# A two-layer mixture-of-experts kernel: the scatters' clears replaced by waits for landings, a longer ring of result rows, and a reordered head of layer 1

## The chip, the cores and the metric

The program runs on 1 core of one Trainium2 chip. The metric is device microseconds of one launch. Engines are named as in the profile: PE multiplies matrices, DVE, ACT and POOL work on vectors, SP issues most DMAs, and POOL issues those DMAs whose rows go to addresses held in a tile (scatters).

## The reference

x has 32 sequences of 128 steps with 128 features, 4096 tokens in all. Cut to what matters:

```
def layer0(x, f, c, coeffs):           # one new row per token
    h = polynomial of degree 2 in (f, c, x) with 3x3x3 coefficients, elementwise
    probs = softmax((h @ Wg + bg) / 5); take the two largest, renormalised
    return sum over the 2 chosen experts e of gate_e * (gelu(h @ W1[e] + b1[e]) @ W2[e] + b2[e])
x1 = x + layer0(...)
def layer1(x1, c):
    h = scan over the 128 steps: h_t = tanh(x1_t @ Wx + b + h_{t-1} @ Wh), h_0 = c
    xn = layernorm(h);  probs = softmax(xn @ gate_w.T); the two largest, renormalised
    return swiglu_shared(h) + sum over the 2 chosen of gate_e * swiglu_e(h)
out = x1 + layer1(x1, c)
```

Each layer has 8 experts with a hidden width of 256. All is float32.

## The kernel before

The tokens are taken in 8 blocks of 512. Both layers sort the work by expert, through DRAM. A token's row (128 values, its gate and its own number) is scattered to its expert's region in `regions[layer]`, once for each of the two picks. One scatter takes 128 rows: a tile and a pick. The regions are then read back in slots of 128 rows that belong to one expert each, 71 a layer. A slot goes through PE (turn, up, turn, down), ACT and DVE, and its 128 result rows are scattered to `results[layer]`, where a token finds its two parts. So POOL issues 64 scatters and 71 result scatters for each layer, 270 in all.

The stages, in order of time:

- First stage (to about 133 us). Layer 0's rows and router, in groups of 1, 2, 2, 2 and 1 blocks. `scatter0(g)` (L518) issues a group's 8 or 16 scatters through `send` (L508). Two row buffers are used in turn, so ACT's `copy_z` (L590) of groups 2 to 4 waits until the scatters of the group two before it have landed.
- Slots of layer 0 (about 110 to 228). SP's `slot_rows` (L391) loads 65 KB a slot into a ring of 18 places; after the last slot of the first table a landing wait and more rows follow. PE, ACT and DVE have a `slots0` each. DVE's `gate_result` (L1035) writes the result into the ring `y_row` of `OUT_RING` = 12 rows, and waits before that until the result 12 before has landed. `send_result` (L543) scatters it. `FIRST_X1_AT` = 63 is the result behind which DVE adds up block 0's input of the recurrence (`add_one(0)`, `sum_x1(0)`), which needs the load of parts that SP makes when the first 47 results have landed; PE turns it at slot `FIRST_TURN_AT` = 72.
- Recurrence (about 228 to 338). 128 steps in 8 bodies (`stream_body`, L674, L1096, L1527): PE multiplies the state, ACT does the tanh, and the step after needs it. Between the steps stands other work of the block before: its shared expert, its router (`variance1`, `logits1`, `choose`, `multiply`, `gates`, `positions`) and the scatters of its rows, `scatter1(m)` (L528), 8 a block. The inverse standard deviation of a block is a power on POOL, `inv_std` (L539), and DVE's `logits1` waits for it. A body of DVE is in program order, so the second `multiply`, for which PE waits at the last step of the body, stands behind `logits1` and `choose`. `scatter_step(m)` (L109) is the step for which scatter m waits, and `VAR_STEP` says which scatters stand before a block's `inv_std` in POOL's order. `ONE_AT` says in which body DVE's `add_one(n)` stands; it waits for the load of block n's parts.
- Slots of layer 1 (about 338 to 492). Four slots of the last block's shared expert, then 71. They begin with a table of 40 slots, made by `sum_table(2)` and `write_table(2)`, for which the scatters of blocks 0 to 5 must have landed. The last two blocks' 16 scatters are issued between the results (`SCATTER_AT`): block 6's eight before result 0, block 7's one before each of results 8 to 15. The last block's router is spread over the first slots of DVE.
- End. When result 54 has landed SP loads the parts of blocks 0 to 5 (six loads of 512 KB), and after result 70 those of blocks 6 and 7; DVE adds them and the output is stored. DVE's `add_parts` for blocks 0 to 2 stands behind results 61, 64 and 67.

POOL's order is written out by hand at the end of its block (L550 to L572). In front of each scatter of the first stage, each result and each scatter of the last 16, `rest()` (L502) clears a tile of 128 x 256 values that nobody reads, and waits for its end. `send` waits, in layer 1 only, until the scatter of the tile before, with the same pick, has landed, which is the one two ahead in POOL's order. These are the two ways in which POOL is kept from issuing scatters back to back:

```
if layer and t:
    pool.wait_ge(scattered[layer][q][k], 16 * sent)
```

## Time and profile before

| | us |
|---|---|
| median of 3 runs | 504.58 (502.69 to 506.09) |
| the profiled execution's own time | 504.37 |
| its span | 502.6 |
| POOL busy | 354.0 (70%), of which clears 72.3 in 222 |
| PE busy | 415.2 (83%) |
| DVE busy | 340.9 (68%) |
| ACT busy | 207.6 (41%) |

The span runs from the first to the last instruction of the profiled execution; all starts below are us from its begin. "Busy" of a scatter on POOL is the time of its instruction, not of the transfer. In a row of a timeline the bracket gives the idle time of the engine before the instruction and what ended it.

### The profile page before, as it was taken

How to read it: one execution, taken by the hardware profiler on the slowest of the kernel's cores; microseconds unless marked ns; L12 is line 12 of the kernel's file. 1: busy time of each engine (PE TensorE's matmuls, PEld its weight loads, DVE VectorE, ACT ScalarE, POOL GpSimd, SP SyncE). 2: the span in 40 equal slices, each digit the busy share in tenths (PEclk: the TensorE clock that was granted, in tenths of full speed). 3: DMA queues.
4: the chain of work that ended last, by engine and by line, in shares of the span. 5: the costliest groups of instructions: out<-in, count | busy, mean ns of one | idle time of the engine just before them, and what ended most of it. 6: DMA issues, size and time to landing. Idle time of an engine off the chain costs nothing.

```text
span 502.6 us, 10430 instructions
## 1 busy us (share of the span) xinstructions
PE 415.2 (83%) x2428; PEld 330.2 (66%) x2428; DVE 340.9 (68%) x1299; ACT 207.6 (41%) x660; POOL 354.0 (70%) x511
## 2 busy tenths in 40 slices
PE   4697876459899988989999999997986999999730
PEld 3474654446677777776777787874765877888520
DVE  4789776296567666686568777786887665676562
ACT  1121230305566555663544554443433454555310
POOL 0558888888888888788516666654767888788881
PEclk9989767576989999999999999998998999999875
DMA  5993111125523333352231111113322432331755
GB/s 154 302 331 97 41 41 42 43 67 122 123 80 92 86 86 86 110 170 75 74 89 38 45 43 38 44 32 74 88 70 64 117 94 80 86 86 53 256 164 177
DMA packets 48152, 49.80 MB, mean 99 GB/s; under 512 B 8627, under 2 KB 37246, under 8 KB 47966
## 3 DMA queue, kind: packets, MB, share of 16 engines
q1 hardware_dynamic: 38680, 30.46, 22.9%
q0 software_dynamic: 8640, 17.84, 10.7%
q10 hardware_dynamic: 774, 0.84, 0.6%
q8 instruction: 23, 0.38, 0.3%
q14 instruction: 35, 0.29, 0.2%
HBM read 27.99 MB, written 21.12 MB: 98 GB/s over the span
## 4 chain that ended last, share of the span: by engine, by line
PE 56%; issue 15%; POOL 11%; DVE 8%; DMA 6%; SPq 1%; ACT 1%; another core or an unknown queue 1%; DVEq 0%; POOLq 0%; ACTq 0%
PE banks L1265 47%; POOL regions L515 7%; PE banks L1269 6%; DMA parts<-results 3%; PE banks L1354 3%; POOL pause L505 3%; POOL results L547 1%; DMA results<-y_row,y_dest 1%; DVE y_row L1047 1%; DMA base<-in_x 1%; SPq L408 1%; DVE act_row L1143 0%; DMA regions<-parts,pos 0%; DVE y_dest L1046 0%
## 5 line engine op out<-in xcount | busy, mean ns | idle before, releaser
L547 POOL DMA_INDIRECT results<-y_row,y_dest x142 | 138.9, 978 | 44.2 <-POOL pause L505 21.2
L515 POOL DMA_INDIRECT regions<-first_w,pos x64 | 62.0, 968 | 47.2 <-ACT hT L649 27.4
L505 POOL MEMSET pause<- 128x256 f32 x222 | 72.3, 326 | 7.7 <-issue 7.4
L515 POOL DMA_INDIRECT regions<-parts,pos x64 | 64.4, 1006 | 18.0 <-POOL pause L505 18.0
L631 ACT COPY act_col<-banks 128x256 f32<-128x256 f32 x146 | 54.3, 372 | 14.3 <-PE banks L1269 10.2
L649 ACT ACTIVATE hT<-banks,pcol 128x32 f32<-128x32 f32 x128 | 36.8, 287 | 55.5 <-PE banks L1265 46.8
L708 ACT ACTIVATE silu_row<-banks 128x256 f32<-128x256 f32 x75 | 28.8, 384 | 72.2 <-PE banks L1265 47.5
L1269 PE MATMUL banks<-const_sb,act_row 128*128 128x128 f32 x292 | 57.4, 279 | 0.5 <-issue 0.5
L1269 PEld LDWEIGHTS banks<-const_sb,act_row 128*128 128x128 f32 x292 | 42.1, 145 | 19.7 <-issue 3.1
L1265 PEld LDWEIGHTS banks<-hT,wh 128*128 128x128 f32 x256 | 39.1, 188 | 23.7 <-ACT hT L649 14.6
L1265 PE MATMUL banks<-first_w,act_col 128*128 x284 | 46.5, 287 | 8.9 <-issue 4.8
L1143 DVE TENSOR_TENSOR act_row<-silu_row,banks 128x256 f32<-128x256 f32 x75 | 31.3, 419 | 29.7 <-issue 14.3
L1265 PE MATMUL banks<-hT,wh 128*128 128x32 f32 x256 | 50.3, 279 | 0.0
L1265 PE MATMUL banks<-first_w,state 128*128 x142 | 47.9, 421 | 2.1 <-issue 0.9
L1265 PEld LDWEIGHTS banks<-first_w,act_col 128*128 128x128 f32 x284 | 37.7, 193 | 14.8 <-issue 14.8
L1265 PE MATMUL banks<-wd,act_col 128*128 x284 | 44.5, 281 | 0.9 <-issue 0.9
L1265 PE MATMUL banks<-wgu_hi,state_hi 128*128 x71 | 35.8, 504 | 5.3 <-DVE act_row L1143 4.1
L625 ACT ACTIVATE act_row<-silu_row 128x256 f32<-128x256 f32 x71 | 29.6, 417 | 24.7 <-issue 12.5
L1265 PEld LDWEIGHTS banks<-wd,act_col 128*128 128x128 f32 x284 | 38.2, 196 | 1.3 <-issue 1.3
L1044 DVE TENSOR_TENSOR y_row<-banks,first_w 128x128 f32<-128x128 f32 x71 | 20.4, 287 | 26.7 <-PE banks L1265 19.5
L1265 PE MATMUL banks<-hT,sw_raw 128*128 128x256 f32 x112 | 38.0, 421 | 0.0
L1033 DVE TENSOR_TENSOR silu_row<-banks,first_w 128x256 f32<-128x256 f32 x71 | 29.7, 420 | 10.0 <-PE banks L1265 5.9
(192 smaller groups left out, 872.1 us busy)
## 6 DMA issues: line engine op xcount, KB each, us to landing
parts<-results SPq DMA_DIRECT2D x16, 512.0 KB, 4.0
hT<-regions SPq DMA_DIRECT2D x71, 65.0 KB
wgu<-regions SPq DMA_DIRECT2D x71, 65.0 KB
results<-y_row,y_dest POOLq DMA_INDIRECT x142
base<-in_x SPq DMA_DIRECT2D x12, 128.0 KB, 3.1
out<-base SPq DMA_DIRECT2D x20, 64.0 KB
regions<-const_sb SPq DMA_DIRECT2D x18, 65.0 KB
first_w<-in_L_ffn_W SPq DMA_DIRECT2D x1, 1024.0 KB, 7.5
```

What stands on the lines that cost most here:

```text
L505: pool.memset(pause[:, :], 0.0).then_inc(rested, 1)
L515: pool.indirect_dma_start(regions[layer], bass.IndirectOffsetOnAxis(ap=poss[layer][q][:, t, k:k + 1], axis=0), hrows[layer][:, q, t, k, :] ...
L547: pool.indirect_dma_start(results[layer], bass.IndirectOffsetOnAxis(ap=y_dest[:, s:s + 1], axis=0), y_row[:, s, :], None).then_inc(results ...
L625: nc.scalar.activation(act_row[:, j % ACT_RING, :], silu_row[:, j % SILU_RING, :], ACT.Gelu).then_inc(slot_act[0], 1)
L631: nc.scalar.copy(act_col[:, j % ACT_RING, :], act_turned_ps[:, j % 2, 0:HID]).then_inc(act_copied[layer], 1)
L649: nc.scalar.activation(hT[:, hcols(n, step_col(s), B)], rnn_ps[:, p, step_col(s):step_col(s) + B], ACT.Tanh, bias=pcol[:, ROW_CB:ROW_CB + ...
L708: nc.scalar.activation(silu_row[:, q % SILU_RING, :], up_ps[:, q % 2, 0:HID], ACT.Silu).then_inc(slot_silu, 1)
L1033: dve.tensor_tensor(silu_row[:, j % SILU_RING, :], up_ps[:, j % 2, 0:HID], b1[:, bass.ds(e * HID, HID)], ALU.add).then_inc(biased, 1)
L1044: link(dve.tensor_tensor(y, result, b2[:, bass.ds(e * D, D)], ALU.add))
L1143: dve.tensor_tensor(act_row[:, q % ACT_RING, :], silu_row[:, q % SILU_RING, :], up_ps[:, q % 2, HID:2 * HID], ALU.mult).then_inc(slot_act[ ...
L1265: return nc.tensor.matmul(dst, w, v, start=start, stop=stop, **kw)
L1269: ins = nc.tensor.transpose(bank[:, t * P:(t + 1) * P], tile, ident)
```

## The change

- `rest()`, its tile and its semaphore go: no clears at all.
- `send` waits in both layers: each scatter behind the first two of a group or block waits for the landing of the same pick's scatter of the tile before.
- `send_result` waits, from result 2 on, for the landing of the result two before (`IN_FLIGHT` = 2), ahead of the wait for its row. The landings are counted on 12 semaphores (`OUT_MARKS`) as before.
- The ring of result rows has 24 places, and `gate_result` waits for the result 24 before.
- `add_one(0)` and `sum_x1(0)` stand behind result 66, in the last results of DVE's `slots0`, and PE turns block 0 at slot 74.
- `inv_std(0)` stands between results 68 and 69 of layer 0, and no longer behind result 70.
- `add_one` of blocks 5, 6 and 7 stands in bodies 2, 3 and 4, and no longer all in body 1.
- The last eight scatters of the recurrence (block 5's) wait for steps 113 to 123 where it was 115 to 128. Two more of them come before `inv_std(6)`.
- The table of layer 1's first 40 slots is made in DVE's body 7, between the second `multiply` and `gates`. It was split over the first two slots.
- `inv_std(7)` stands behind four of block 6's scatters. It was before them.

```diff
--- before.py
+++ after.py
@@ -77,7 +77,7 @@
 ROW = D + 2
 PAD_ROWS = E * REGION
 PAD_DEST = 1.0e6
-ROWS_RING, OUT_RING = 18, 12
+ROWS_RING, OUT_RING, OUT_MARKS = 18, 24, 12
 AHEAD, ACT_LAG, DOWN_LAG = 3, (3, 2), (5, 4)
 STATE_RING, SILU_RING, ACT_RING = 4, 3, 4
 
@@ -103,12 +103,13 @@
 
 
 VAR_STEP = 5
-ONE_AT = {0: (1,), 1: (4,)}, {0: (2, 3), 1: (5, 6, 7)}
+ONE_AT = {0: (1,), 1: (4,)}, {0: (2, 3), 2: (5,), 3: (6,), 4: (7,)}
 
 
 def scatter_step(m):
 
-    return min(2 * STEPS + 3 + 2 * m, STEPS * NB)
+    last = m - (SPLIT - 1) * NT * TOPK
+    return 2 * STEPS + 3 + 2 * m if last < 0 else STEPS * (NB - 1) + 1 + 3 * last // 2
 
 
 POST_AT = {"logits": 3, "one": 4, "two": 5, "gates": 8, "rows": 9, "ranks": 11, "blocks": 14, "slots": 16}
@@ -131,7 +132,8 @@
     return [r for r in rows if r < LAYER_SLOTS[1]]
 
 
-FIRST_X1_AT, FIRST_TURN_AT = 63, ALL_SLOTS + 1
+FIRST_X1_AT, FIRST_TURN_AT = 66, ALL_SLOTS + 3
+FIRST_STD_AT = 69
 HELD_ROWS = ALL_SLOTS // ROWS_RING * ROWS_RING + -(-BLK // ROW)
 
 
@@ -139,7 +141,8 @@
 FIRST_OUT = 2
 
 
-PAUSE = 256
+LAST_STD_BEHIND = 4
+IN_FLIGHT = 2
 
 
 def b_use(n):
@@ -299,7 +302,7 @@
         rt.update({k: sb("rt_" + k, [P, GT, E + 1]) for k in ("d", "th", "num", "den", "e")})
         rs = {k: sb("rs_" + k, [P, GT]) for k in ("m1", "s1", "s2", "sum", "top", "den", "inv")}
         picks = rt["pick0"], rt["pick1"]
-        unused, pause = sb("unused", [P, 1]), sb("pause", [P, PAUSE])
+        unused = sb("unused", [P, 1])
         stats, moments = sb("stats", [P, NT, 6]), sb("moments", [P, NT, 2])
         var, rstd = sb("var", [P, NT]), sb("rstd", [P, NT])
         hrows = [hrow0, hrow1]
@@ -341,12 +344,12 @@
             sem(s) for s in ("x1_ready", "x1_turned", "x1_copied", "rnn_ready", "h_done", "b_ready", "b_free", "var_ready", "rstd_ready")]
         (pair_ready, silu_done, prod_done, down1_done, base_done, wgu_cast, wgu_split, high_ready, slot_silu) = [
             sem(s) for s in ("pair_ready", "silu_done", "prod_done", "down1_done", "base_done", "wgu_cast", "wgu_split", "high_ready", "slot_silu")]
-        biased, rested = sem("biased"), sem("rested")
+        biased = sem("biased")
         turned, state_ready, up_ready, slot_act, act_turned, act_copied, result_ready, y_ready = [
             by_layer(s) for s in ("turned", "state_ready", "up_ready", "slot_act", "act_turned", "act_copied", "result_ready", "y_ready")]
         one_added, summed = sem("one_added"), sem("summed")
         rows_in = [sem(f"rows_in{s}") for s in range(ROWS_RING)]
-        results_out = [sem(f"results_out{s}") for s in range(OUT_RING)]
+        results_out = [sem(f"results_out{s}") for s in range(OUT_MARKS)]
         parts1_in = [sem(f"parts1_in{n}") for n in range(NB)]
         dve_chain, scatter_go = sem("dve_chain"), sem("scatter_go")
 
@@ -411,8 +414,8 @@
 
             def results_landed(layer, count):
 
-                for s in range(OUT_RING):
-                    sp.wait_ge(results_out[s], 16 * (earlier(layer, s, OUT_RING) + ring_uses(s, OUT_RING, count)))
+                for s in range(OUT_MARKS):
+                    sp.wait_ge(results_out[s], 16 * (earlier(layer, s, OUT_MARKS) + ring_uses(s, OUT_MARKS, count)))
 
             def load_parts(n):
                 sp.dma_start(parts[:, n, :, :], result_rows[1][n]).then_inc(parts1_in[n], 16)
@@ -497,20 +500,12 @@
                     delta[:, :].unsqueeze(1).unsqueeze(1).to_broadcast([96, 4, 4, B]),
                     ALU.mult).then_inc(sfac_ready, 1)
 
-            rests = [0]
-
-            def rest():
-
-                rests[0] += 1
-                pool.memset(pause[:, :], 0.0).then_inc(rested, 1)
-                pool.wait_ge(rested, rests[0])
-
             def send(layer, n, t, k):
 
                 ring = 2 + layer
                 q = n % ring
                 sent = tiles_on(layer, q, n) + t
-                if layer and t:
+                if t:
                     pool.wait_ge(scattered[layer][q][k], 16 * sent)
                 pool.indirect_dma_start(regions[layer], bass.IndirectOffsetOnAxis(ap=poss[layer][q][:, t, k:k + 1], axis=0),
                                         hrows[layer][:, q, t, k, :], None).then_inc(scattered[layer][q][k], 16)
@@ -522,7 +517,6 @@
                 pool.sem_inc(scatter_go, 1)
                 for t in range(tiles_of(0, g)):
                     for k in range(TOPK):
-                        rest()
                         send(0, g, t, k)
 
             def scatter1(m):
@@ -542,10 +536,12 @@
 
             def send_result(layer, r):
 
-                s = r % OUT_RING
+                s, mark, sent = r % OUT_RING, r % OUT_MARKS, (r - IN_FLIGHT) % OUT_MARKS
+                if r >= IN_FLIGHT:
+                    pool.wait_ge(results_out[sent], 16 * (earlier(layer, sent, OUT_MARKS) + (r - IN_FLIGHT) // OUT_MARKS + 1))
                 pool.wait_ge(y_ready[layer], layer * SHARED_SLOTS + r + 1)
                 pool.indirect_dma_start(results[layer], bass.IndirectOffsetOnAxis(ap=y_dest[:, s:s + 1], axis=0),
-                                        y_row[:, s, :], None).then_inc(results_out[s], 16)
+                                        y_row[:, s, :], None).then_inc(results_out[mark], 16)
 
             pool.wait_ge(sfac_ready, 3)
             for n in range(1, POOL_FACTORS):
@@ -554,21 +550,22 @@
             for g in range(NG):
                 scatter0(g)
             for r in range(LAYER_SLOTS[0]):
-                rest()
+                if r == FIRST_STD_AT:
+                    inv_std(0)
                 send_result(0, r)
             m = 0
             for i in range(1, NB):
-                inv_std(i - 1)
+                if i > 1:
+                    inv_std(i - 1)
                 while m < SPLIT * NT * TOPK and scatter_step(m) < STEPS * (i + 1) + VAR_STEP:
                     scatter1(m)
                     m += 1
-            inv_std(NB - 1)
             for r in range(LAYER_SLOTS[1]):
                 for i, at in enumerate(SCATTER_AT):
                     if at == r:
-                        rest()
+                        if i == LAST_STD_BEHIND:
+                            inv_std(NB - 1)
                         scatter1(SPLIT * NT * TOPK + i)
-                rest()
                 send_result(1, r)
 
 
@@ -1037,7 +1034,8 @@
                 s, q = r % OUT_RING, layer * SHARED_SLOTS + r
                 dve.wait_ge(result_ready[layer], q + 1)
                 if r >= OUT_RING:
-                    dve.wait_ge(results_out[s], 16 * (earlier(layer, s, OUT_RING) + r // OUT_RING))
+                    mark, uses = r % OUT_MARKS, (r - OUT_RING) // OUT_MARKS + 1
+                    dve.wait_ge(results_out[mark], 16 * (earlier(layer, mark, OUT_MARKS) + uses))
                 row, y = rows[layer][:, r % ROWS_RING, :], y_row[:, s, :]
                 gate, result = row[:, D:D + 1], result_ps[:, q % 2, 0:D]
                 if layer == 0:
@@ -1060,11 +1058,11 @@
                         write_table(1)
                     if j >= lag:
                         gate_result(0, j - lag, experts[k - lag])
-                    if j - lag == FIRST_X1_AT:
+                for j in range(LAYER_SLOTS[0] - lag, LAYER_SLOTS[0]):
+                    gate_result(0, j, experts[k - (LAYER_SLOTS[0] - 1 - j)])
+                    if j == FIRST_X1_AT:
                         add_one(0)
                         sum_x1(0)
-                for j in range(LAYER_SLOTS[0] - lag, LAYER_SLOTS[0]):
-                    gate_result(0, j, experts[k - (LAYER_SLOTS[0] - 1 - j)])
 
             def add_one(n):
 
@@ -1115,6 +1113,8 @@
                     logits1(i - 1)
                     choose(1, i - 1)
                     multiply(i - 1, 1)
+                    if i == NB - 1:
+                        make_table(2)
                     gates(1, i - 1, (i - 1) % 3)
                 for n in ONE_AT[1].get(i, ()):
                     add_one(n)
@@ -1159,14 +1159,12 @@
 
             def slots1():
                 lag, last = DOWN_LAG[1], NB - 1
-                sum_table(2)
                 for q in range(SHARED_SLOTS + LAYER_SLOTS[1]):
                     if q == POST_AT["ranks"]:
                         positions(1, last, last % 3)
                         find_ends(3)
                     multiply_slot(q)
                     if q == 1:
-                        write_table(2)
                         add_shared(last - 1, (last - 1) % 2)
                     if q == 2:
                         variance1(last, last % 2)
```

## Rows read from the trace of the kernel before

**Rows 1.** The page, part 4: the chain that ended last, by engine.
```profile
PE 56%; issue 15%; POOL 11%; DVE 8%; DMA 6%; SPq 1%; ACT 1%; another core or an unknown queue 1%; DVEq 0%; POOLq 0%; ACTq 0%
```

**Rows 2.** Timeline of POOL, both stages of layer 0: start us, busy us, what, idle before it.
```profile
30.19 1.14 POOL L515 DMA_INDIRECT regions<-parts,pos  x1 [0.53 <-POOL pause L505]
...
59.08 0.33 POOL L505 MEMSET pause<- 128x256 f32 x1
59.68 0.96 POOL L515 DMA_INDIRECT regions<-parts,pos  x1 [0.28 <-POOL pause L505]
...
133.21 0.96 POOL L547 DMA_INDIRECT results<-y_row,y_dest  x1 [0.28 <-issue]
...
205.41 0.96 POOL L547 DMA_INDIRECT results<-y_row,y_dest  x1 [0.28 <-POOL pause L505]
...
223.67 0.96 POOL L547 DMA_INDIRECT results<-y_row,y_dest  x1 [0.28 <-DVE y_row L1047]
...
241.91 0.96 POOL L547 DMA_INDIRECT results<-y_row,y_dest  x1 [0.28 <-POOL pause L505]
...
246.26 1.04 POOL L541 TENSOR_TENSOR rstd<-var,const_sb 128x4 f32<-128x4 f32 x1
```

**Rows 3.** Timeline of POOL in the recurrence.
```profile
294.86 0.96 POOL L515 DMA_INDIRECT regions<-first_w,pos  x1 [0.30 <-issue]
296.64 0.95 POOL L515 DMA_INDIRECT regions<-first_w,pos  x1 [0.83 <-issue]
297.91 0.96 POOL L515 DMA_INDIRECT regions<-first_w,pos  x1 [0.32 <-ACT hT L649]
```

**Rows 4.** Timeline of POOL in the slots of layer 1.
```profile
346.14 1.04 POOL L541 TENSOR_TENSOR rstd<-var,const_sb 128x4 f32<-128x4 f32 x1 [3.97 <-DVE var L833]
...
352.62 0.98 POOL L515 DMA_INDIRECT regions<-first_w,pos  x1 [1.38 <-DMA regions<-first_w,pos]
...
356.92 0.96 POOL L515 DMA_INDIRECT regions<-first_w,pos  x1 [1.42 <-DMA regions<-first_w,pos]
...
376.84 0.97 POOL L547 DMA_INDIRECT results<-y_row,y_dest  x1 [2.45 <-DVE y_row L1047]
...
402.85 0.96 POOL L547 DMA_INDIRECT results<-y_row,y_dest  x1 [0.28 <-POOL pause L505]
...
464.92 0.96 POOL L547 DMA_INDIRECT results<-y_row,y_dest  x1 [0.28 <-POOL pause L505]
...
490.62 0.96 POOL L547 DMA_INDIRECT results<-y_row,y_dest  x1 [0.28 <-POOL pause L505]
```

**Rows 5.** The chain of waits in order of time, three stretches: start us, us, what.
```profile
93.65 2.29 DMA regions<-parts,pos
...
207.79 3.75 DMA parts<-results
...
490.62 2.23 DMA results<-y_row,y_dest
```

**Rows 6.** Timeline of DVE, two stretches.
```profile
228.36 0.29 DVE L1044 TENSOR_TENSOR y_row<-banks,first_w 128x128 f32<-128x128 f32 x1 [2.13 <-DMA results<-y_row,y_dest]
...
247.34 0.19 DVE L841 TENSOR_TENSOR rt_logit<-banks,rstd 128x32 f32<-128x32 f32 x1 [0.41 <-POOL rstd L541]
...
251.28 0.69 DVE L1087 TENSOR_TENSOR first_w<-first_w,banks 128x512 f32<-128x512 f32 x1
...
343.55 0.18 DVE L1022 CAST table<-first_w 128x40 int32<-128x40 f32 x1
```

**Rows 7.** Timeline of ACT: first tanh of blocks 0 and 2.
```profile
228.29 0.29 ACT L649 ACTIVATE hT<-banks,pcol 128x32 f32<-128x32 f32 x1 [1.63 <-PE banks L1265]
...
255.27 0.29 ACT L649 ACTIVATE hT<-banks,pcol 128x32 f32<-128x32 f32 x1 [0.50 <-PE banks L1265]
```

**Rows 8.** Two stretches; the last columns are PE's clock, DMA share and GB/s.
```profile
28.00:38.00 10.00, 9.64 (x68) 7.89 (x66) 8.08 (x26) 2.61 (x7) 7.00 (x11) 0.92 1.09 339
465.00:480.00 15.00, 11.34 (x68) 9.57 (x66) 8.82 (x31) 5.22 (x18) 12.49 (x19) 0.89 0.79 277
```

## The prediction

> **What bounds the kernel now.** I read the chain of waits first, for which engine the end hangs on. It names PE for 56% and POOL for 11% [rows 1], but it hides what paces PE. So I went to the timeline of POOL. In the first stage and in both slot stages it is an unbroken row of scatters, each clear 0.33 us, 0.28 us until the scatter starts, and 0.96 us of the scatter: 1.57 us each [rows 2]. From 30.19 to 133.21 it issues the 64 scatters of the first layer (1.61 us each), to 205.41 results 0 to 46 (72.2 us, 1.57 each), and result 68 at 241.91. PE's slots keep this pace because the output ring of 12 rows fills. The recurrence between the slot stages is different: its tanh steps go from 228.29 and block 2 begins at 255.27 [rows 7], and POOL doesn't set its pace. In the second layer POOL sends 87 scatters from 348 to 490.62 [rows 4]. So the question is POOL's pitch: 1.57 us now, and what it is when it waits for landings.
>
> **The pitch after the change.** The trace of before holds it already, since the scatters of layer 1 have always waited for the landing two ahead, and in the recurrence they have no clear. There they start 1.78 and 1.27 us after one another, in turn; over two it is 3.05 us, 1.52 each [rows 3]. POOL runs behind its steps there, so it is the landing that holds it. This is made of a landing at 2.29 us after the start, as ACT and SP see it when little else moves (2.29 and 2.23) [rows 5], and of some 0.76 until POOL starts the next. With no wait at all the pitch would be 0.96 + 0.30 = 1.26. So in quiet the change wins 0.05 us a scatter, and only the clear's place is taken by a wait.
>
> Beside other traffic the wait is dearer, and a clear isn't. After the burst of row loads at 345 the two waiting scatters start 4.30 us apart for two (352.62 to 356.92, its cause given as the landing): 2.15 each [rows 4]. With one 512 KB load of parts under way, the result sent at 223.67 let DVE go on only at 228.36, 4.69 later [rows 2, 6]; with POOL's longer restart that is some 5.4 for two, 2.7 each. Before, POOL went on at 1.57 through all of that. The ends of the unknown pitch are thus 1.26 and 2.7. I take 1.52 where the DMA engines are quiet, 2.15 in bursts of row loads and 2.7 under the six joint loads at the end, by the nearest row each.
>
> The Trainium skill, DMA: Bandwidth & Descriptors, section Anatomy of one DMA, puts the fixed cost of such a DMA at about 2.0 us, mostly the write's receipt, and its section Latency and other measured facts has the memory's latency grow from 0.2 us to 2 us at high load. The quiet landings of 2.2 to 2.3 us agree with the first and the 4.3 and 4.7 us agree with the second. By the fixed cost alone, 66 KB would land in an estimated 2.15 us everywhere, and the first rival below would be the forecast.
>
> **Part by part.** *First stage.* The first six scatters run while weights load, at a DMA share of 1.09 [rows 8]; at 2.15 instead of 1.57 they lose 3.5 us. Some 15 beside the first row loads go half-way between quiet and burst, 1.84: +4. The other 43 gain 0.05 each, -2, and the first two of each of four later groups don't wait, -0.5 a group: -2. Result 0 goes 3.5 late, at 136.7. The landing that frees the row buffer for ACT (the scatter of 93.65 [rows 5]) comes some 2 to 3 late, and PE's slots with it; that is hidden, since PE waits for POOL anyway.
>
> *Results of layer 0.* 46 results with one in ten as in a burst: 0.9 x 1.52 + 0.1 x 2.15 = 1.58, 72.9 us, +0.7: result 46 at 209.6. Then the five first loads of parts (3.75 us each and 0.4 between [rows 5]) take 21 us, in which I take 2.0 each; then 1.52. For 22 results 10.5 x 2.0 + 11.5 x 1.52 = 38.5, before 36.5: +2.0. Result 68 at 248.1.
>
> *Ring of 24 and add_one(0) at row 66.* The last gate no longer waits for result 58 but for 46, which is also what the first load of parts waits for. So the recurrence starts at 209.6 + 2.3 + 0.2 + 3.75 = 215.9 (parts there), + 1.4 (two sums) + 1.2 (two gates) + 2.1 (PE and first step) = 220.6, against 228.29 [rows 7]: 7.7 us early. What is late next is on POOL: inv_std(0) stands behind result 68. It ends at 248.1 + 0.96 + 0.3 + 1.04 = 250.4; before, DVE had it at 247.34 [rows 2, 6]. Block 1 begins at 220.6 + 13.6 and its logits are there some 5 us on, so DVE waits for it from about 239, and the second multiply behind it ends 4.6 us later (247.34 to 251.28 + 0.69 [rows 6]): 255.0. PE needs that at the last step of block 1, then 1.5 us for eight matmuls and the step. Block 2 begins at 256.5, against 255.27 [rows 7]: +1.2. The 7.7 us are given back as a stall of PE in block 1. The parts of blocks 5 to 7 come some 6 late, and are asked for one to three blocks later than before, so that costs nothing.
>
> *Recurrence.* 13.6 us a block as before, so +1.2 to its end.
>
> *Head of layer 1.* make_table(2) in block 7 brings the table from 343.55 [rows 6] to some 341; the steps of the last eight scatters, up to five earlier, are half used up by landings, and two of them now stand before inv_std(6), 1.5 us for DVE. First row load 2 early, hidden because multiply_slot(0) and positions(1, 6) stand behind the table in DVE and come 2 and 4 us late. inv_std(7) stood first on POOL (346.14 [rows 4]) and now stands behind four scatters from about 344.3: rstd at 351.5, and DVE needs it at about 349.5. That moves all slots by 2 us. Without cover this order costs up to 5.
>
> *Slots of layer 1.* Result 7 at 376.84 + 2 (it waited for DVE). Then eight scatters and eight results in turn: each waits only for its kind, four ahead, so they run at 1.26: 16 x 1.26 = 20.2, result 15 at 399.0 against 402.85 [rows 4]. 39 results at 0.85 x 1.52 + 0.15 x 2.15 = 1.61: 63.0; result 54 at 462.0 against 464.92. It releases the six loads of parts, at a DMA share of 0.79 [rows 8]: 12 us at 2.7, so 4.4 results where 7.6 went, and 11.6 at 1.52: 29.7 instead of 25.7. Result 70 at 491.7, +1.1. From there to the end is the same work.
>
> **Sum.** +1.2 + 1.1 = +2.3 us on the profiled execution's 504.37 (span 502.6 and 1.8 around it): 506.7, given as 507.0. The median of the runs before is 504.58, 0.2 above the profiled one; I don't correct for that.
>
> **Rivals.** *Landings stay quiet.* If neighbours delay the landings only where I saw it, or reads and writes hardly meet, the pitch is 1.52 all through: 132 intervals from 29.4, less 2.5, put result 68 at 228.3; then block 2 begins at 228.3 + 2.3 + 4.6 + 1.5 = 236.7, 18.6 us early, and with 2 more in the slots the time is 484. For it: 1.52 is very regular in rows 3. Against it: that stretch has little traffic. Half of it gives 494. Chance 0.25.
>
> *Row loads delay a third of the landings.* The place is the two slot stages, where SP loads 65 KB a slot. If 35 in 100 results go at 2.15, the mean is 1.74, 0.16 more for 46 + 39 results, and the time is 507 + 13.5 = 520. The kernel is slower by over 1% from about one in six in both stages on. For it: rows 4 and 6 are the only waits for landings beside traffic, and both are long. Against it: they stand in bursts. Chance 0.25.
>
> *The change doesn't do what it says:* the waits could stand where the landing has long come, and POOL would run at 1.26. The regular 1.78 of rows 3 speaks against it; it is a corner of the first rival, and it would be cut by PE.
>
> **Chances.** My forecast 0.5, from 500 to 513. About 1% is what a measurement of this kernel can tell from no change, so the same means 499.5 to 509.6. Faster is 0.22, all from the first rival; slower 0.32, of which 0.2 from the second and 0.12 from the forecast's upper part; the same 0.46. The range is 493 to 518: it takes the first rival to its half and the second nearly whole. The forecast's own range is 500 to 513.
>
> **What would show it.** Right: no clears; POOL's results 1.27 and 1.78 apart in turn in quiet; result 0 at 135 to 139 and result 68 at 246 to 250; the first tanh near 221, then a gap of some 8 us in the tanh steps at the end of block 1 with DVE waiting for rstd; only four or five results in the 12 us after the six loads. Wrong: result 68 before 240 (landings undisturbed), or a mean pitch over 1.65 between results 0 and 46 (the second rival), or block 2 beginning before 252 (the 7.7 us kept).

## The result and the profile after

The changed kernel is slower by 6.6%: 540.42 us against 505.49 us (medians of ten runs each, taken side by side), ratio 1.066, 95% interval 1.061 to 1.071. (The ratio is taken over the fast runs of both kernels, so it isn't the quotient of the two medians, which is 1.069.) The forecast was 507.0 with a range of 493 to 518. The profiled execution took 535.91 us, its span is 534.1. All of the 31.5 us by which the span grew are there when POOL issues the last result.

The page of the changed kernel, parts 1, 4 and 5 in extracts (part 5: line, engine, what, count | busy us, mean ns | idle before it and what ended most of that):

```profile
PE 432.0 (81%) x2428; PEld 343.1 (64%) x2428; DVE 337.1 (63%) x1299; ACT 205.2 (38%) x660; POOL 278.9 (52%) x289
...
PE 57%; DVE 14%; issue 12%; another core or an unknown queue 8%; POOL 3%; ACT 3%; DMA 2%; SPq 1%; DVEq 0%; POOLq 0%; ACTq 0%
...
L543 POOL DMA_INDIRECT results<-y_row,y_dest x142 | 137.0, 965 | 120.3 <-DVE y_row L1045 57.1
```

POOL is busy 278.9 us where it was 354.0, as it should be without 222 clears, and it has dropped in the chain from 11% [rows 1] to 3%. It now sits idle 120.3 us before its results, and nearly half of that is for DVE. So POOL isn't what the others wait for; they got slower. "Another core or an unknown queue" has 8%, in a program on one core: waits whose end no recorded signal explains. (Many of the signals are missing from the trace, as the last programs below show, so such a name says little.)

Timeline of POOL after (start us, busy us, what, idle before it):

```profile
45.30 0.96 POOL L510 DMA_INDIRECT regions<-parts,pos  x1 [0.32 <-DMA regions<-parts,pos]
46.57 0.96 POOL L510 DMA_INDIRECT regions<-parts,pos  x1 [0.31 <-DMA regions<-parts,pos]
...
101.62 0.96 POOL L510 DMA_INDIRECT regions<-parts,pos  x1 [9.38 <-issue]
...
137.55 0.96 POOL L543 DMA_INDIRECT results<-y_row,y_dest  x1 [1.30 <-DVE y_row L1045]
...
217.70 0.96 POOL L543 DMA_INDIRECT results<-y_row,y_dest  x1 [0.38 <-issue]
...
256.08 0.96 POOL L543 DMA_INDIRECT results<-y_row,y_dest  x1 [0.30 <-issue]
266.23 1.42 POOL L535 TENSOR_TENSOR rstd<-var,const_sb 128x4 f32<-128x4 f32 x1 [9.19 <-DVE var L830]
...
423.32 0.95 POOL L543 DMA_INDIRECT results<-y_row,y_dest  x1 [0.30 <-issue]
...
492.62 0.95 POOL L543 DMA_INDIRECT results<-y_row,y_dest  x1 [1.21 <-DVE y_row L1045]
...
522.17 0.96 POOL L543 DMA_INDIRECT results<-y_row,y_dest  x1 [0.37 <-DMA results<-y_row,y_dest]
```

These rows answer to [rows 2] and [rows 4]. Result 0 is 4.3 us late, result 46 is 12.3 late (217.70 for 205.41), result 68 14.2, result 70 of layer 1 31.5. In the first stage scatters follow each other after as little as 1.27 us, landing wait and all, and after 1.35 on the mean from 42.75 to 91.29. But between results 0 and 46 the mean is 80.15 / 46 = 1.74 us.

The recurrence moved with it. Timeline of ACT after, first tanh of blocks 0 and 2, against 228.29 in [rows 7] and 254.48 (the 255.27 there is the second step of block 2):

```profile
248.83 0.29 ACT L646 ACTIVATE hT<-banks,pcol 128x32 f32<-128x32 f32 x1 [0.43 <-PE banks L1263]
...
275.82 0.29 ACT L646 ACTIVATE hT<-banks,pcol 128x32 f32<-128x32 f32 x1 [0.83 <-PE banks L1263]
```

Why DVE is late shows best in the first stage. The ranks of a group, PE, POOL and DVE together:

```profile
59.90 0.17 DVE L912 TENSOR_TENSOR parts<-rt_e,rs_inv 128x8 f32<-128x8 f32 x1
...
61.18 3.10 PE L1263 MATMUL banks<-rt_mask,const_sb 128*128 128x56 f32 x14
...
66.75 0.96 POOL L510 DMA_INDIRECT regions<-parts,pos  x1 [0.34 <-issue]
67.79 0.23 DVE L926 TENSOR_TENSOR rt_rank<-banks,const_sb 128x64 f32<-128x64 f32 x1 [7.72 <-issue]
```

PE's last matmul of the ranks ends at 64.28, and the addition that needs only that starts at 67.79, 3.5 us later. In the kernel before, the same addition was there 0.1 us after PE's end:

```profile
58.44 1.68 PE L1265 MATMUL banks<-rt_mask,const_sb 128*128 128x56 f32 x14
...
60.22 0.23 DVE L929 TENSOR_TENSOR rt_rank<-banks,const_sb 128x64 f32<-128x64 f32 x1 [1.40 <-PE banks L1265]
```

In the slots it is the same on a smaller scale: at 165 us PE goes on unhindered, while ACT and DVE both stand still for 1.7 us and resume within 0.23 us of each other:

```profile
165.41 0.61 PE L1263 MATMUL banks<-first_w,act_col 128*128 x4
...
165.97 0.60 PE L1263 MATMUL banks<-first_w,state 128*128 x2
166.22 0.37 ACT L628 COPY act_col<-banks 128x256 f32<-128x256 f32 x1 [1.79 <-PE banks L1267]
166.45 0.29 DVE L1042 TENSOR_TENSOR y_row<-banks,first_w 128x128 f32<-128x128 f32 x1 [1.68 <-PE banks L1263]
```

So the question for the experiments: is it the clears' going, the new waits, or the moved parts that makes DVE and ACT late, and by what?

### The profile page after: what moved, and what is told of

Read it like the earlier page. It is cut to its first block, busy times and chain, and to the rows that moved or that the text cites. A ratio compares the mean times of both kernels' runs of the same rounds, so it can differ in the third digit from the quotient of the medians.

```text
span 534.1 us, 10163 instructions
## 1 busy us (share of the span) xinstructions
PE 432.0 (81%) x2428; PEld 343.1 (64%) x2428; DVE 337.1 (63%) x1299; ACT 205.2 (38%) x660; POOL 278.9 (52%) x289
## 4 chain that ended last, share of the span: by engine, by line
PE 57%; DVE 14%; issue 12%; another core or an unknown queue 8%; POOL 3%; ACT 3%; DMA 2%; SPq 1%; DVEq 0%; POOLq 0%; ACTq 0%
PE banks L1263 48%; PE banks L1267 7%; POOL results L543 2%; PE banks L1352 2%; DVE y_row L1045 1%; DMA parts<-results 1%; DVE act_row L1143 1%; DVE state_lo L1136 1%; POOL regions L510 1%; DVE stream L803 1%; DVE y_row L1042 1%; DVE stream L801 1%; DMA base<-in_x 1%; ACT act_col L628 1%
## 5 line engine op out<-in xcount | busy, mean ns | idle before, releaser
L543 POOL DMA_INDIRECT results<-y_row,y_dest x142 | 137.0, 965 | 120.3 <-DVE y_row L1045 57.1
L1263 PEld LDWEIGHTS banks<-hT,wh 128*128 128x128 f32 x256 | 41.8, 197 | 24.8 <-ACT hT L646 15.9
L1263 PEld LDWEIGHTS banks<-first_w,act_col 128*128 128x128 f32 x284 | 39.0, 199 | 15.7 <-issue 15.4
L1263 PE MATMUL banks<-wd,act_col 128*128 x284 | 45.8, 286 | 2.8 <-issue 2.1
L1030 DVE TENSOR_TENSOR silu_row<-banks,first_w 128x256 f32<-128x256 f32 x71 | 29.7, 420 | 19.4 <-issue 10.9
L1263 PEld LDWEIGHTS banks<-wd,act_col 128*128 128x128 f32 x284 | 39.3, 200 | 3.9 <-issue 3.8
L1263 PE MATMUL banks<-hT,sw_raw 128*128 128x256 f32 x112 | 40.1, 441 | 0.0
L1263 PE MATMUL banks<-parts,xpow 96*128 96x512 f32 x48 | 34.1, 870 | 1.7 <-DVE parts L782 1.7
```

Source lines behind the costliest of these rows:

```text
L543: pool.indirect_dma_start(results[layer], bass.IndirectOffsetOnAxis(ap=y_dest[:, s:s + 1], axis=0), y_row[:, s, :], None).then_inc(results ...
L1030: dve.tensor_tensor(silu_row[:, j % SILU_RING, :], up_ps[:, j % 2, 0:HID], b1[:, bass.ds(e * HID, HID)], ALU.add).then_inc(biased, 1)
L1263: return nc.tensor.matmul(dst, w, v, start=start, stop=stop, **kw)
```

## Experiments: which part of the change

The first four runs take the change apart. Chips differ a little: the kernel before took 516 to 517 us where these runs were made, and 505 where the result was. So every run stands as a ratio to the kernel before beside it, and positions from a timeline are compared up to result 68 only. (Runs that change little show result 46 and result 68 within 2 us of the kernel before, but the first tanh near 241 for 228.)

**The clears alone.**

```diff
             def rest():
-                rests[0] += 1
-                pool.memset(pause[:, :], 0.0).then_inc(rested, 1)
-                pool.wait_ge(rested, rests[0])
+                return
```

> The kernel before with the clears taken out and nothing else. Spacing theory (scatters that follow each other within 0.3 us keep DVE and ACT idle): at least 535 us, first result of layer 0 at 137 us or later. Theory of the waits (POOL's waits for landings do the harm): no slower than before, 495 to 506. Theory of the order (the moved parts do it): no slower than before.

Measured: 553.7 us, ratio 1.067 (1.056 to 1.077). The clears' going alone makes the whole loss, with no wait added and nothing moved. The trace has the clearest sign so far. Timeline of DVE in this run, at the end of the first stage:

```profile
126.89 0.18 DVE L1019 CAST table<-stream 128x32 int32<-128x32 f32 x1 [1.22 <-DVE stream L1018]
...
127.08 0.15 DVE L952 COPY counts<-banks 128x8 f32<-128x8 f32 x1
130.39 0.17 DVE L953 TENSOR_TENSOR ends<-counts,const_sb 128x8 f32<-128x8 f32 x1 [3.16 <-remote]
131.79 0.17 DVE L954 CAST table<-ends 128x8 int32<-128x8 f32 x1 [1.23 <-DVE ends L953]
```

DVE waits 1.2 us for its own signal, that of the instruction before it. In the kernel before such a step leaves no idle time worth a bracket. And the last scatter of the stage started at 126.95: some 4 us later the signals are still late. The first result starts only at 147.69, 14.5 us later than in the kernel before. This looks like a backlog and not like two instructions in each other's way.

**Clears and waits.** The changed kernel with the clears of the kernel before at their old places:

```diff
+                        rest()
                         send(0, g, t, k)
...
+                rest()
                 send_result(0, r)
...
+                        rest()
                         scatter1(SPLIT * NT * TOPK + i)
+                rest()
                 send_result(1, r)
```

> The changed kernel with a clear in front of each scatter again where the kernel before had one, the landing waits kept. Spacing theory: 500 to 508, POOL's pitch 1.57 again. Theory of the waits: 530 or more. Theory of the order: 530 or more.

Measured: 541.28 us, 1.044 (1.033 to 1.054). The spacing theory falls as it was written: with its clears back the kernel should have been as fast as before. The number fits the theory of the waits, which the run without any of them had just ruled out as the only cause. So there are two causes: the waits have a price of their own once the clears are there. Timeline of POOL in this run:

```profile
123.03 0.96 POOL L519 DMA_INDIRECT regions<-parts,pos  x1 [2.19 <-DMA regions<-parts,pos]
...
124.60 0.96 POOL L519 DMA_INDIRECT regions<-parts,pos  x1 [0.28 <-POOL pause L509]
...
126.88 0.96 POOL L519 DMA_INDIRECT regions<-parts,pos  x1 [0.99 <-DMA regions<-parts,pos]
```

Here late landings do hold POOL, which a kernel at 1.57 us cannot catch up.

**Clears, and no waits.** As before, but `send` waits in layer 1 only, `send_result` doesn't wait for landings, and the ring has 12 places again:

```diff
-                if t:
+                if layer and t:
...
-                if r >= IN_FLIGHT:
+                if False:
...
-ROWS_RING, OUT_RING, OUT_MARKS = 18, 24, 12
+ROWS_RING, OUT_RING, OUT_MARKS = 18, 12, 12
```

> The changed kernel with the clears again, without the new landing waits and with a ring of 12 result rows, so only the moved parts stay. Spacing theory: 500 to 508. Theory of the waits: 500 to 508. Theory of the order: 530 or more.

Measured: 520.38 us, 1.004 (1.000 to 1.008). The moved parts carry at most 0.8%, and the theory of the order is out.

**Clears in the first stage alone** (the changed kernel, `rest()` in `scatter0`):

> The changed kernel with clears in the first stage alone (64 of 222). Spacing theory: first result at 132 to 134 us, as before, then 1.75 us a result as in the changed kernel: about 533 us in all. Theory of the waits: first result at 137 us, the time of the changed kernel, 540.

Measured: 548.8 us, 1.059 (1.048 to 1.069). A miss: the first result came at 145.8 us, not at 132 to 134, since there the clears stand beside the new landing waits, and some 12 us go to these. The loss of the dense results came on top. The run separates less than I had meant it to.

The landing waits one at a time, in the kernel before with all its clears. First the wait in the first stage:

```diff
-                if layer and t:
+                if t:
```

> The kernel before, clears and all, with the landing wait of the first stage and nothing else. By the reading of the run with clears and waits, late landings hold POOL there: first result of layer 0 at 143 to 146 us for 133, and 1.5 to 2.5% slower in all. If that run's loss came from the results' waits: first result near 134 and within 0.5%.

Measured: 521.83 us, 1.009 (1.005 to 1.013), so 5 us lost. The first result is at 148.4 us, some 15 late, in a profiled execution that took 528.5 us, so this place may be a few us rough. The place was right, and the price half of what was expected. Layer 0's slots made nothing up: result 68 is still 15.7 us late (257.57 for 241.91). The first tanh is at 247.1 where runs that change little have 240 to 242, so most of the delay goes between result 68 and the recurrence, where these runs have time to spare. Then the results' waits:

```diff
+                if r >= 2:
+                    pool.wait_ge(results_out[sent], 16 * (earlier(layer, sent, OUT_RING) + (r - 2) // OUT_RING + 1))
                 pool.wait_ge(y_ready[layer], layer * SHARED_SLOTS + r + 1)
```

> The kernel before, clears and all, with a wait for the landing of the result two before in front of each result, and nothing else. If late landings hold POOL: 2 to 3.5% slower (the run with clears and all waits lost 4.35%, the one with the first stage's alone 0.9%), layer 0's results at 1.70 us or more. If the rest of that loss came from the moved parts: within 0.5% of before.

Measured: 536.88 us, 1.041 (1.033 to 1.048); the results of layer 0 go at 1.77 us. The same wait with 4 in flight for 2:

> As the run before it, but each result waits for the landing of the one four before. If it is the landing that holds POOL, it has come by then (four results at 1.57 are 6.3 us, and landings take up to 6): within 0.5% of before. If the wait as an instruction costs: as much slower as with two in flight.

Measured: 516.93 us, 1.002 (0.999 to 1.005). So it is the landing, not the wait as an instruction, and two in flight is too tight beside row loads, where four is free. The waits of POOL with two in flight, from result 0 to 68 (engine, line, waited for: us in total, times, longest):

```profile
POOL results L549 <- DMA results<-y_row,y_dest: 13.2, 9, 1.9
```

Nine late landings, 13.2 us, in 69 results. A pitch of 1.57 leaves no slack to absorb them.

**All but clears and tight waits.** The last run of this kind: the changed kernel with clears, the first stage's wait out, and four results in flight, so the ring of 24 and every moved part stay.

```diff
-IN_FLIGHT = 2
+IN_FLIGHT = 4
```

> The changed kernel with the clears again, without the first stage's wait and with four results in flight instead of two, so with the ring of 24 and every moved part. If the whole loss is the clears' going and the tight waits: 0 to 0.8% over before. If the ring or the moved parts carry some of it: 1.5% or more.

Measured: 520.48 us, 1.008 (1.004 to 1.012). The ring and the moved parts give nothing, and cost a little. What is lost are the clears and the two tight waits.

## Experiments: what the clears did

If the clears were only POOL time, shorter ones should be faster. The size of the clear was changed, and its place.

```diff
-PAUSE = 256
+PAUSE = 64
```

> The kernel before with clears of 64 values for 256, an estimated pitch of 1.38 us (0.14 for 0.33 us of clear) where it was 1.57 and is 1.26 without clears. If the harm grows evenly as the pitch shrinks: about 4% over the kernel before. If there is a pitch below which it sets in: either no change or the whole 6.6%.

> The kernel before with clears of 160 values for 256, pitch about 1.46 us. Even growth of the harm: 2 to 3% slower. A threshold below 1.46: as fast or 1 to 2% faster, by the shorter pitch of the results. A threshold above: 5% slower.

> The kernel before with clears of 384 values for 256, pitch 1.57 + 0.13 = 1.70 us. If 1.57 is already free of stalls, POOL's pitch counts where it is the bound (about 140 of the 270 scatters): 1.5 to 4% slower. If stalls still fall with the pitch: within 1% of before or faster.

| clear | pitch in the last group of the first stage, us | results 0 to 46, us | ratio to the kernel before |
|---|---|---|---|
| none | 1.26 | 1.74 | 1.067 (1.056 to 1.077) |
| 64 values | 1.48 | 1.78 | 1.057 (1.047 to 1.066) |
| 160 | 1.49 | 1.78 | 1.038 (1.030 to 1.047) |
| 256 (before) | 1.57 | 1.57 | 1 |
| 384 | 1.68 | 1.68 | 1.023 (1.016 to 1.030) |

(With 64 values the undisturbed pitch of the first stage is 1.41.) The curve has its foot near 256. Above it POOL's pitch is what counts; below it the results get no faster, though POOL could issue them faster, and everything else gets slower. The 160 values gave a pitch of 1.49 and not the 1.46 expected, so a threshold below 1.49 is out. The loss is steep right below the foot (3.8% within 0.1 us of undisturbed pitch, 2.9% more over the 0.2 us below that), so in the slots the point from which it grows lies not far under 1.57. In the first stage it lies lower: the last run of the next section has 1.49 there and loses nothing. Waits of POOL with 160 values, from result 0 to 68:

```profile
POOL results L547 <- DVE y_row L1047: 20.8, 22, 1.9
```

In the kernel before this was 7.3 us in all over the same stretch.

**Time or writing?** Two clears of 1 value, each with its wait, for each one of 256.

```diff
-PAUSE = 256
+PAUSE = 1
...
+                for _ in range(2):
                     pool.memset(pause[:, :], 0.0).then_inc(rested, 1)
```

> The kernel before with two clears of 1 value, each waited for, for each clear of 256: about the same time between scatters (0.28 + 0.07, twice), but nearly nothing written. If only the time between the scatters counts: within 1% of the kernel before. If the write of 128 x 256 values itself is what helps: 4 to 7% slower, as without clears.

Measured: 542.87 us, 1.047 (1.040 to 1.055). By what I wrote ahead, the writing would be what helps. The trace says otherwise. The first stage ran at 1.51 to 1.63 us with the first result at 130.6, 2.6 us before the kernel before. The loss is in the results, where the clears and the three waits in a row cost POOL more than a big clear does:

```profile
151.74 0.27 POOL L506 MEMSET pause<- 128x1 f32 x2
152.61 0.96 POOL L548 DMA_INDIRECT results<-y_row,y_dest  x1 [0.61 <-issue]
```

0.27 + 0.61 + 0.96 = 1.84 us a result, 0.27 more than 1.57, for 142 results: that alone is 38 us, where 26 were lost. The run made POOL slower, and so doesn't answer for the results; for the first stage it says that time is enough. The first program of the next section says it without the kernel: two clears of 1 value, at a pitch of 1.54, leave no signal late.

**Mean rate or shortest gap?** Two clears before every second scatter, none before the others.

> The kernel before with two clears in front of every second scatter and none in front of the others: the mean pitch stays 1.57 us, but half of the scatters follow 0.3 us behind another. If the mean rate of scatters counts: within 1% of before. If the short gap counts: 3 to 6% slower.

Measured: 524.69 us, 1.011 (1.003 to 1.019), with results 0 to 46 at 1.66 us. Half the scatters follow 0.3 us behind another and little is lost, no more than POOL's own pitch explains (a pitch of 1.68 cost 2.3% above). The mean rate counts.

**The clears of the first stage alone taken out:**

> The kernel before without the clears of the first stage alone (64 of 222). If the stalls sit where the dense scatters are: first result of layer 0 at 140 us or later, then a pitch of 1.57 as before, about 2 to 3% slower in all. If the loss of the run without any clears comes from the results: within 0.7% of before.

Measured: 532.75 us, 1.030 (1.023 to 1.037). The last scatter of the stage starts at 129.8 us, earlier than before, but the first result only at 150.4. From there the results go at 1.61 us. (The profiled execution took 7 us more than the median, so 150.4 is rough too.) Stalls sit where the dense scatters are, as the theory had it.

## Experiments: the signals by themselves

Does it take this kernel at all? The next program has nothing of it. In each stretch DVE adds 1 to a tile again and again, each addition waiting for the signal of the one before, ACT and PE pass a tile to and fro, and POOL scatters rows from a tile that nobody touches:

```
for i in range(N):
    if size:
        rest(size)
    if kind == "landing" and i >= 2:
        pool.wait_ge(landed[k][i % 2], 16 * (i // 2))
    pool.indirect_dma_start(regions[k], ..., data, None).then_inc(landed[k][i % 2], 16)
```

> A program of its own, which only copies x to the output. Ten stretches: in each DVE runs a chain of 150 additions on 128x64, each waiting for its own signal, PE and ACT pass a 128x128 tile to and fro 34 times, and POOL issues 20 scatters of 128 rows of 520 bytes, in this order: none at all; without clears; clears of 64; clears of 256; a wait for the landing two ahead; that wait and clears of 256; two clears of 1; without clears, rows of 72 bytes; without clears again; clears of 256 again. If dense scatters by themselves delay the signals between engines, the stretches without clears and with clears of 64 show DVE steps or PE-ACT rounds of over 1 us and take several us longer than the first, and those with 256 do not. If it takes the rest of the kernel (row loads, reads of DRAM, several engines' registers), all stretches show the same DVE and PE-ACT times within 5%.

Measured: in the three stretches without clears (pitch 1.28), the last of the 34 rounds of PE and ACT comes 44.8, 44.7 and 45.8 us after the first; in all other stretches it is 38.1, as with no scatter at all. DVE's chain agrees, except that in the stretch with landing waits alone, which comes to a pitch of 1.40, five of its signals are up to 0.53 us late. Timeline of DVE and of ACT in the first of them, whose scatters run from 43.79 to 68.22:

```profile
43.53 15.76 DVE L123 TENSOR_SCALAR link<-link 128x64 f32<-128x64 f32 x61 [5.96 <-ACTq L57]
60.15 0.20 DVE L123 TENSOR_SCALAR link<-link 128x64 f32<-128x64 f32 x1 [0.87 <-DVE link L123]
60.86 0.20 DVE L123 TENSOR_SCALAR link<-link 128x64 f32<-128x64 f32 x1 [0.52 <-DVE link L123]
...
68.66 0.20 DVE L123 TENSOR_SCALAR link<-link 128x64 f32<-128x64 f32 x1 [1.21 <-DVE link L123]
...
71.49 0.20 DVE L123 TENSOR_SCALAR link<-link 128x64 f32<-128x64 f32 x1 [1.19 <-DVE link L123]
72.19 16.93 DVE L123 TENSOR_SCALAR link<-link 128x64 f32<-128x64 f32 x74 [0.51 <-DVE link L123]
```

```profile
59.74 0.27 ACT L108 COPY state<-banks 128x128 f32<-128x128 f32 x1 [0.89 <-PE banks L138]
60.89 0.27 ACT L108 COPY state<-banks 128x128 f32<-128x128 f32 x1 [0.89 <-PE banks L138]
63.71 0.27 ACT L108 COPY state<-banks 128x128 f32<-128x128 f32 x1 [2.54 <-remote]
66.54 0.27 ACT L108 COPY state<-banks 128x128 f32<-128x128 f32 x1 [2.57 <-remote]
...
72.21 0.27 ACT L108 COPY state<-banks 128x128 f32<-128x128 f32 x1 [2.56 <-remote]
73.36 0.27 ACT L108 COPY state<-banks 128x128 f32<-128x128 f32 x1 [0.89 <-PE banks L138]
```

61 additions in 15.76 us, 0.26 each, while the first twelve scatters go out, no more than beside scatters with clears. From the thirteenth scatter on an addition comes every 0.7 or 1.4 us and a round takes 2.84 for 1.15. Then, 3.0 us after the last scatter has ended (68.22 + 0.96), all is well at once. That is a backlog, and it can be sized: from the first scatter to the end of the trouble are 72.2 - 43.8 = 28.4 us for 20 scatters, 1.42 us each. The stretches with rows of 72 bytes (294.0 to 322.3) and the third without clears (339.9 to 368.2) give 28.3 both. So each scatter takes 1.42 us of something that the signals of DVE, ACT and PE need too, whatever its bytes. At a pitch over that nothing is seen; below it the shortfall adds up, 0.14 us a scatter.

The lateness lies before the semaphore moves, not in the engine that waits. In the quiet part the trace has an addition's increment 0.01 us after its end; between 59 and 72 us those that it has come 0.28 to 1.18 us after, and the next addition starts 0.02 us behind each.

The trace itself has a gap there. A scatter that lands adds 16 to its semaphore, one at a time, and the trace keeps these increments as events. Of the 320 of a stretch it has 308 and 306 with clears of 256, 310 with these and landing waits, 299 with two clears of 1, 128 with clears of 64, 97 with landing waits alone, and 67, 62 and 45 (the short rows) without clears. So where signals are late, most of their records are missing too, and "remote" or "issue" as a releaser often means no more than that.

This leaves one thing open: the kernel is already slow at a pitch of 1.49. A second program made the stretches twice as long and added row loads as the slots have them.

> A program of its own, which only copies x to the output. Eight stretches of up to 40 scatters; DVE's chain of 290 and 56 PE-ACT rounds in each, and in some 40 row loads of 65 KB by SP, two in flight, as the slots have them: loads alone; scatters without clears; clears of 64; clears of 64 and loads; clears of 160 and loads; clears of 256 and loads; no clears and DVE idle; landing waits and loads. Backlog theory (a scatter takes about 1.42 us of something that all signals share, and the loads take of the same): loads alone show no delay; without clears the delays begin near the 13th scatter and end near 40 x 1.42 us after the first; clears of 64 alone show none; with loads, clears of 64 and 160 show delays and those of 256 none or few. Rival (the loads don't matter): no delays in any stretch with loads and clears. With DVE idle the delays begin later, if DVE's own signals fill the same backlog.

| stretch | pitch, us | last round late, us after the first scatter | for each scatter | longest ACT round, us |
|---|---|---|---|---|
| loads alone | - | none late | - | 1.15 |
| no clears | 1.276 | 56.5 | 1.41 | 5.61 |
| clears of 64 | 1.414 | 57.7 | 1.44 | 2.16 |
| 64 and loads | 1.430 | 57.9 | 1.45 | 2.89 |
| 160 and loads | 1.515 | none late | - | 1.15 |
| 256 and loads | 1.595 | none late | - | 1.16 |
| no clears, DVE idle | 1.265 | 55.7 | 1.39 | 5.63 |
| landing waits and loads | 1.543 | none late | - | 1.15 |

Forty scatters without clears do far more harm than twenty: ACT's rounds last 92.4 us from first to last for 63.2. The trouble outlasts the last scatter by 134.9 - (128.2 + 0.96) = 5.7 us, and 40 scatters that lack 0.14 each leave a backlog of 5.6. Here is how it looks in the windows of this program (length; busy us and count of PE, PEld, DVE, ACT, POOL; clock, DMA share, GB/s), the stretch without clears once it is late, and one of 160 values with loads:

```profile
95.00:135.00 40.00, 7.55 (x20) 4.61 (x19) 7.16 (x36) 2.48 (x10) 25.96 (x27) 1.00 0.15 47
...
355.00:418.00 63.00, 43.42 (x111) 27.43 (x110) 55.62 (x217) 14.58 (x55) 48.08 (x79) 1.00 0.39 85
```

Ten ACT copies in 40 us for one in 1.15, at a DMA share of 0.15; 55 in 63 us at a DMA share of 0.39. It isn't the traffic. With clears of 64 in quiet I had expected no delay: over 40 scatters the pitch of 1.41 is just too dense, where 20 had hidden it. The loads take hardly any of the shared thing (1.44 to 1.45). DVE's signals take a little: with DVE idle a scatter's share is 1.39 for 1.41, and the first late round begins 20.2 us after the first scatter for 17.1. As in the first program, the trace lacks most landing events where rounds are late (it has 86 to 134 of 640), and has more where none is (336 to 413). The slots have three engines signalling each other several times within each 1.57 us, which might raise what a scatter's turn takes from 1.42 to over 1.5. No run shows it in the slots, and the small share of DVE's signals here gives it little support: why the slots need 1.57 stays open.

**Bursts.** If short bursts are free, the clears of two bursts can go: the last eight scatters of the first stage and block 6's eight.

```diff
+                        if g < NG - 1:
-                        rest()
+                            rest()
                         send(0, g, t, k)
...
+                        if at:
-                        rest()
+                            rest()
                         scatter1(SPLIT * NT * TOPK + i)
```

> The kernel before without the clears of two bursts of eight: the last eight scatters of the first stage and block 6's eight at the head of layer 1. If a backlog of some ten scatters is free: POOL is 2.4 us earlier behind each, and the kernel 0.2 to 1% faster. If any dense stretch delays the rest: 0.5 to 1.5% slower.

Measured: 517.54 us, 1.004 (1.001 to 1.007). POOL was 3.6 us earlier at result 0 (129.6 us), and by result 23 the lead was gone (169.40 for 169.35). No harm to speak of and no gain: behind a burst the slots seem to have nothing to spare.

**Shorter clears where there is room.** Clears of 160 in the first stage, 256 elsewhere.

> The kernel before with clears of 160 values in the first stage and of 256 elsewhere. In the run with 160 everywhere the first result came 2.1 us earlier and the loss was behind it. If the slots of layer 0 stand against POOL's pitch: 1 to 2 us faster, 0.2 to 0.4%. If POOL's lead is eaten by late signals, as with the bursts: within 0.3% of before or slower.

Measured: 516.68 us, 0.997 (0.993 to 1.001). It is the best of the variants and can't be told from the kernel before. No version beat it.

## Why the prediction was wrong

*The pitch.* Of the step "landing 2.29 + 0.76 restart, so 1.52 in quiet", the landing holds and the restart doesn't. In the first program by itself the trace has all 16 increments of 52 scatters; the last comes at least 2.27 us after the start, 2.37 at the median. POOL starts the next scatter about 0.3 us after it, so 2.54 for two is possible, and the first stage ran at 1.35. Nor is the corner that I put aside, that POOL "would run at 1.26", what happens: in that program landing waits alone gave 1.40 over 20 scatters, and the last eight of them go in the rhythm of [rows 3], with the landing named:

```profile
188.54 0.96 POOL L93 DMA_INDIRECT regions<-data,pos  x1 [0.81 <-DMA regions<-data,pos]
189.81 0.98 POOL L93 DMA_INDIRECT regions<-data,pos  x1 [0.30 <-issue]
191.54 0.96 POOL L93 DMA_INDIRECT regions<-data,pos  x1 [0.75 <-DMA regions<-data,pos]
```

So landings may have set the 3.05 us for two in [rows 3]; no run tests those rows. Beside row loads the same waits gave 1.543. This error is small, and alone it would have made the forecast too slow, not too fast.

*What a clear costs.* This is the step that failed. I wrote "only the clear's place is taken by a wait", and priced the clear by POOL alone, as the 0.31 us between 1.57 and 1.26; its going cost the other engines nothing in the sum, without a reason given. The clear was cover for every other engine: it kept the scatters at a mean of 1.57 us. With the clears gone, and everything else kept, the time is 6.7% up, as much as the whole change. No line of the profile names this price: nothing waits for a clear but POOL.

*First stage.* Result 0 was forecast at 136.7 and came at 137.55. That is the right number from a wrong sum. Landings beside the weight loads cost 5.8 us over the first four intervals, more than the 3.5 for six that I had. The 35 scatters behind them gained all of it back and 2.4 more, at their shorter pitch. Then POOL waited 9.38 us for positions that DVE made late, the step that I didn't have, and gained a third of that back by the end of the stage.

*Results of layer 0.* Forecast 1.58 us a result and result 46 at 209.6; it was 1.74 and 217.70. The text had said that a pitch over 1.65 there would mean the second rival, "row loads delay a third of the landings", with 1.74 and 520 us. The pitch is its number and the cause is only partly it. Of POOL's waits in this stage, landings have 14.9 us and DVE's rows 21.4:

```profile
POOL results L543 <- DVE y_row L1045: 21.4, 13, 2.5
POOL results L543 <- issue: 18.7, 45, 1.5
POOL results L543 <- DMA results<-y_row,y_dest: 14.9, 13, 2.1
```

The 18.7 us of "issue" hide some of both, since many events are missing.

With the clears kept, that rival is real and dearer than I had it: two in flight costs 4.1%, at 1.77 us a result where I had 1.58. So the term for late landings was mis-sized as well: I had one in ten at 0.63 us more than in quiet, and the trace names nine in 69 that hold POOL 1.5 us each, with some that have no event not counted. But in the changed kernel it doesn't add to the other loss, since the run without clears and without waits is as slow (1.067 and 1.066).

*Head of the recurrence.* I had the first tanh 7.7 us early and DVE waiting for `inv_std(0)`. It came 20.5 us late, and POOL waited 9.2 us for DVE's variance. The gap at the end of block 1 isn't there; block 2 begins 27.0 us after block 0, for 26.2 before. This term never came into play, because it rests on POOL as the late one.

*Recurrence.* From the first tanh to the last, 112.7 us against 108.9. Block 7 alone is 5.0 longer (16.8 for 11.8), and the rest 1.2 shorter. In block 7 PE's granted clock was in part at its lower level, 1.2 GHz; in the windows (last columns clock, DMA share, GB/s) the same kernel at 340 and at 352:

```profile
340.00:350.00 10.00, 9.25 (x62) 7.45 (x61) 7.50 (x39) 4.39 (x14) 5.79 (x6) 1.00 0.15 49
352.00:361.00 9.00, 9.00 (x33) 8.09 (x34) 5.31 (x22) 2.62 (x9) 6.07 (x7) 0.50 0.12 38
```

33 matmul instructions in 9 us where 62 went in 10. The late signals don't make this: the run without clears has 11.8 us in block 7, at full clock, like nearly all runs built on the kernel before, while those built on the changed kernel have 12.2 to 15.6, with clears or without (14.2, at 0.88, in the run with all but the tight waits). So these 5 us go with the moved parts; which one, no run shows. Over the whole span the clock is 0.877 for 0.91. It is at 0.56 from 60 to 92 us, where it was 0.72, with 64 matmul instructions for 84. How much of the loss the clock makes I can't say; no run holds it fixed.

*Slots of layer 1.* Results 15 to 54 were forecast to take 63.0 us and took 69.3 (62.1 before): the same loss as in layer 0, not taken apart here. Results 54 to 70 were forecast at 29.7 and took 29.55 (25.7 before). That term, with 2.7 us a result under the six joint loads, came out, though here too I can't part landings from signals.

*The chances.* Slower had 0.32 and the range ended at 518. All my cases had POOL as the one that paces the others; none had the others slowed by POOL's rate. The sign for it wasn't in the trace of before, in which nearly all long rows of scatters have clears, and the recurrence sends eight in a block of 13.6 us, 1.7 us each. (In the first rival's sum, the 228.3 needs a start at 30.2 and not at 29.4; nothing hangs on it.)

## What to carry to other kernels

Work that nobody reads, between two operations of one engine, may be there for everybody else: before taking it out, ask at which rate the operations behind it will go, and test that edit alone. Row scatters from POOL have a mean rate that the program's signals can stand (about one in 1.45 us for a nearly idle chip, one in 1.57 in this kernel's slots), at least in executions that are recorded, as all here are. Bursts of eight above it cost little (1.004, 1.001 to 1.007), but a long row does, and the loss shows first on DVE and ACT as idle time without a releaser, and on POOL only as waits for them. A landing wait is no substitute for spacing: two in flight went at 1.35 us in the first stage, which is too dense, and cost 4.1% beside row loads; four in flight cost nothing with the clears kept, and weren't tried without.

## What the runs showed of the hardware that was not expected

- A scatter of 128 rows issued by POOL takes about 1.42 us of something that the signals of DVE, ACT and PE share (28.3 to 28.4 us for 20, 56.5 for 40), although POOL can issue one in 1.27. Rows of 72 bytes take as much as rows of 520. Then even a signal from DVE to itself comes 0.5 to 1.2 us late, and a round of PE and ACT, two signals, takes up to 5.6 us for 1.15.
- The effect begins after about 12 scatters at 1.28 us, 21 at 1.41, and lasts 3.0 us past the last scatter of 20 and 5.7 past that of 40.
- What is shared isn't settled: a scatter of 128 rows has 128 rows to write and 16 increments to make, whatever the bytes, and no run varied these. Every execution here is one that records its instructions, and the records are a candidate: the Trainium skill, NOTIFIC — the notification-queue block, section Overflow: three behaviours, one of which stalls the engine, says that the block that writes them holds its producers back, and doesn't lose a record, when its inner stages fill. The programs of this case agree with that as far as they have a rate and a backlog. They don't agree that nothing is lost: of the landing events the traces of the two programs have 21% or less where rounds are late and 30% or more where none is, and those of the kernels have 1796 of 4320 after the change for 2080 before it; at which stage they are lost isn't seen. So the recording is at its limit just where signals are late. That speaks for it as the cause, but no program ran without records, so it isn't shown. Whether the kernel without clears would be as slow then is open.
- A scatter's landing in quiet is complete 2.37 us after its start (median of 52, 2.27 at the least); the first of its 16 increments comes at 2.10. The Trainium skill, DMA: Bandwidth & Descriptors, section Anatomy of one DMA, has about 2.0 us for the fixed part: near the first increment, and 0.3 to 0.4 short of the last. With the bytes, by the prediction's estimate of 2.15, it is still 0.2 short; the 2.29 that I took was nearer.
